# Layer norm by batch-norm statistics and per-tile ScalarE scaling, with ScalarE's row fetches split 8, 24, 24, 8

## The edit

The order of the first loads is x's first block, then dst. For each block of 20 tiles VectorE takes batch-norm statistics per tile instead of sums, centring and squares. ScalarE applies scale, shift and relu tile by tile for four blocks; VectorE does scale and shift for the fifth, whose relu ScalarE takes with the bf16 cast. GpSimd no longer multiplies; it writes the low part in bf16 itself. VectorE's order of table work and normalising is rearranged. In the passes over the edges ScalarE fetches 8, 24, 24 and 8 rows ahead of the stores of parts 0, 1, 2 and 3, where it fetched 24, 24, 16 and none.

```diff
-            sp.dma_start(dst_a, dst.rearrange("(p j) -> p j", p=FP_)).then_inc(s_dsta, 16)
             for n in range(XB):
                 at = slice(n * XT, (n + 1) * XT)
                 node_dma(sp, X[:, at, :], x_v[:, at, :], s_xblock[n])
+                if n == 0:
+                    sp.dma_start(dst_a, dst.rearrange("(p j) -> p j", p=FP_)).then_inc(s_dsta, 16)
...
# GpSimd
-                    pool.tensor_tensor(X[:, at, :], X[:, at, :],
-                                       rstd[:, at].unsqueeze(2).to_broadcast([NP, LT, D]), ALU.mult) \
-                        .then_inc(s_scaled, 1)
...
-                    pool.tensor_tensor(X[:, at, :], X[:, at, :], Hs[:, at, D:2 * D], ALU.subtract).then_inc(s_r2, 1)
+            for n in range(LB):
+                at = slice(n * LT, (n + 1) * LT)
+                pool.wait_ge(s_mid, n + 1)
+                pool.tensor_tensor(Hs[:, at, 2 * D:3 * D], X[:, at, :], Hs[:, at, D:2 * D], ALU.subtract) \
+                    .then_inc(s_low, 1)
...
# ScalarE (the Square, Relu and three casts per slice of ten tiles are replaced by)
+            for n in range(XB):
+                at = slice(n * XT, (n + 1) * XT)
+                act.wait_ge(s_var, n + 1)
+                nc.scalar.activation(ln_a[:, at], ln_b[:, at], ACT.Sqrt, scale=1.0 / D,
+                                     bias=eps[0:NP, :]).then_inc(s_std, 1)
+                if n < ACT_BLOCKS:
+                    act.wait_ge(s_norm, n + 1)
+                    for t in range(n * XT, (n + 1) * XT):
+                        nc.scalar.activation(X[:, t, :], X[:, t, :], ACT.Relu, bias=shift[:, t:t + 1],
+                                             scale=rstd[:, t:t + 1]).then_inc(s_scaled, 1)
+                act.wait_ge(s_scaled, (n + 1) * XT)
+                for m in range(n * XT // LT, (n + 1) * XT // LT):
+                    at = slice(m * LT, (m + 1) * LT)
+                    nc.scalar.activation(Hs[:, at, 0:D], X[:, at, :], ACT.Relu).then_inc(s_hi, 1)
+                if n == 2:
+                    act.wait_ge(s_dst, 16)
+                    act.wait_ge(s_fread, 1)
+                    nc.scalar.copy(dst_f, dst_i).then_inc(s_dstf, 1)
+                if n >= 2:
+                    for m in range((n - 2) * XT // LT, (n - 1) * XT // LT):
+                        mid_part(m)
+                if n == 3:
+                    convert(0, -1, 0)
+                    convert(1, -1, 1)
+            for m in range(LB - 2 * (XT // LT), LB):
+                mid_part(m)
...
# VectorE
+            def block_stats(n):
+                at = slice(n * XT, (n + 1) * XT)
+                dve.wait_ge(s_xblock[n], 32)
+                for t in range(n * XT, (n + 1) * XT):
+                    nc.vector.bn_stats(stats[:, t, :], X[:, t, :]).then_inc(s_tst, 1)
+                dve.wait_ge(s_tst, (n + 1) * XT)
+                variance(at)
+
+            def block_scale(n):
+                scale_and_shift(slice(n * XT, (n + 1) * XT), n + 1)
+
+            def scale_tiles(n):
+                dve.wait_ge(s_norm, n + 1)
+                for t in range(n * XT, (n + 1) * XT):
+                    ts(X[:, t, :], X[:, t, :], rstd[:, t:t + 1], shift[:, t:t + 1], ALU.mult, ALU.add) \
+                        .then_inc(s_scaled, 1)
+
+            def first_rest(n):
                 at = slice(n * LT, (n + 1) * LT)
+                dve.wait_ge(s_hi, n + 1)
+                stt(out=X[:, at, :], in0=X[:, at, :], scalar=0.0, in1=Hs[:, at, 0:D], op0=ALU.max,
+                    op1=ALU.subtract).then_inc(s_r1, 1)
...
# VectorE's order: block_stats(0) before dst's first table; then block_scale(0), block_stats(1);
# block_scale(1) within the tables; then, before the work on `same`,
+            block_stats(2)
+            first_rest(0)
+            block_scale(2)
+            first_rest(1)
+            block_stats(3)
+            first_rest(2)
+            block_scale(3)
+            first_rest(3)
+            block_stats(4)
...
+            block_scale(4)
+            scale_tiles(4)
...
+            first_rest(4)
+            first_rest(5)
             members(0, -1, 0)
+            first_rest(6)
             split(0, 0)
+            for n in range(7, LB):
+                first_rest(n)
...
# the passes over the edges, ScalarE (ROWH = (3, 3, 2), ROWA = (1, 3, 3, 1), in groups of RN = 8 rows)
                     for b in range(PARTS):
-                        if b < ROWB:
-                            fetch_rows(act, mybir.EngineType.Activation, P // 2, s_rowA,
-                                       range(sum(ROWH[0:b]), sum(ROWH[0:b + 1])))
+                        fetch_rows(act, mybir.EngineType.Activation, P // 2, s_rowA,
+                                   range(sum(ROWA[0:b]), sum(ROWA[0:b + 1])))
                         store_states(k, i * PARTS + b, b, U, i * (PARTS * U) + b * U)
```

More of the change, by code:

```diff
@@ L57 @@
 ROWH = (3, 3, 2)
+ROWA = (1, 3, 3, 1)
 RH = 8
@@ L69 @@
 XB = 5
+ACT_BLOCKS = 4
 EPS = 1e-5
@@ L271, in gnn_kernel @@
         s_same = sem("s_same")
-        s_cen = sem("s_cen")
-        s_sq = sem("s_sq")
         s_var = sem("s_var")
@@ L282, in gnn_kernel @@
         s_low = sem("s_low")
-        s_sq2 = sem("s_sq2")
+        s_tst = sem("s_tst")
         s_dsta = sem("s_dsta")
@@ L680, in _ @@
             rows_of(1, -1, 1)
[L681 to L684, removed]
-                    pool.tensor_tensor(X[:, at, :], X[:, at, :],
-                                       rstd[:, at].unsqueeze(2).to_broadcast([NP, LT, D]), ALU.mult) \
-                        .then_inc(s_scaled, 1)
-                if n >= 3:
-                    at = slice((n - 3) * LT, (n - 2) * LT)
-                    pool.wait_ge(s_mid, n - 2)
-                    pool.tensor_tensor(X[:, at, :], X[:, at, :], Hs[:, at, D:2 * D], ALU.subtract).then_inc(s_r2, 1)
+            for n in range(LB):
[3 more added lines that the diff above has]
+                    .then_inc(s_low, 1)
             def put_and_rows(b, h, odd):
@@ L754, in _ @@
         def _(act):
[L756 to L780, removed]
             def convert(b, h, odd):
@@ L786, in convert, with mid_part @@
                     nc.scalar.copy(sdf[odd][:, :, :], sdg[odd][:, :, :]).then_inc(s_conv, 1)
+            def mid_part(n):
+                at = slice(n * LT, (n + 1) * LT)
+                act.wait_ge(s_r1, n + 1)
+                nc.scalar.copy(Hs[:, at, D:2 * D], X[:, at, :]).then_inc(s_mid, 1)
+            for n in range(XB):
[24 more added lines that the diff above has]
+                mid_part(m)
             def evacuate(b, h, odd):
@@ L801, in evacuate @@
                     nc.scalar.copy(total[odd][:, :], total_ps).then_inc(s_tcopy, 1)
-            convert(0, -1, 0)
-            convert(1, -1, 1)
             blocks(act, evacuate)
@@ L831, in split_messages @@
                         at = slice((n - 2) * LT, (n - 1) * LT)
-                        act.wait_ge(s_r2, LB * k + n - 1)
+                        act.wait_ge(s_r2, LB * (k - 1) + n - 1)
                         nc.scalar.copy(ml_parts[:, at, 1, :], sq[n % 2]).then_inc(s_low, 1)
@@ L893, in _ @@
             groups(act, store_x, batch_norm)
-            act.wait_ge(s_var, LB + 1)
+            act.wait_ge(s_var, XB + 1)
             nc.scalar.activation(ln_a[:, :], ln_b[:, :], ACT.Sqrt, scale=1.0 / D,
                                  bias=eps[0:NP, :]).then_inc(s_std, 1)
-            act.wait_ge(s_norm, LB + 1)
+            act.wait_ge(s_norm, XB + 1)
             def second_norm(g, s, i):
@@ L1133, in scale_and_shift @@
                     op1=ALU.mult).then_inc(s_norm, 1)
-            def centre(n):
-                at = slice(n * LT, (n + 1) * LT)
[L1138 to L1142, removed]
+            def block_stats(n):
[13 more added lines that the diff above has]
+            def first_rest(n):
+                at = slice(n * LT, (n + 1) * LT)
+                dve.wait_ge(s_hi, n + 1)
+                stt(out=X[:, at, :], in0=X[:, at, :], scalar=0.0, in1=Hs[:, at, 0:D], op0=ALU.max,
+                    op1=ALU.subtract).then_inc(s_r1, 1)
             dve.wait_ge(s_const, CONSTS)
@@ L1149, in _ @@
             link(ts(ramp_t[:, :], ramp_p[:, 0:2 * TILES], -0.5 * TILES - 0.5, None, ALU.add))
+            block_stats(0)
             dve.wait_ge(s_dsta, 16)
@@ L1161, in _ @@
                    of.unsqueeze(2).to_broadcast([FP_, FJ, P]), ALU.is_equal).then_inc(s_foh, 1)
-            centre(0)
+            block_scale(0)
+            block_stats(1)
             marks, upto_c, chunk_r, chunk_c, after, node_c, is_last, put_c = early
@@ L1181, in _ @@
             dve.sem_inc(s_tabs, 1)
+            block_scale(1)
             dve.wait_ge(s_tabT, 1)
@@ L1476, in _ @@
             variance(slice(0, TILES))
-            scale_and_shift(slice(0, TILES), LB + 1)
+            scale_and_shift(slice(0, TILES), XB + 1)
             def copy_transposed(g, s, i):
```

## What the kernel has to compute

```python
h = jnp.maximum(_layernorm(x, axis=-1), 0.0)        # x: 12500 nodes x 96, f32
x = x + _L0_gnn_ref(h, edge_index, ...)             # 400,000 edges, sorted by dst
h = jnp.maximum(_layernorm(x, axis=-1), 0.0)
x = x + _L1_gnn_ref(h, edge_index, edge_attr_32, ...)

def _layernorm(x, axis=-1, eps=1e-05):
    m = jnp.mean(x, axis=axis, keepdims=True)
    v = jnp.var(x, axis=axis, keepdims=True)
    return (x - m) / jnp.sqrt(v + eps)

# _L0_gnn_ref: mean of h[src] over the edges of each dst (segment sums), two products, batch norm, relu
# _L1_gnn_ref: two passes of
def _egnn_conv(x, src, dst, edge_attr, W_msg, W_edge, W_root, b):
    msg = x[src] @ W_msg + edge_attr @ W_edge
    agg = jax.ops.segment_max(msg, dst, num_segments=x.shape[0])
    agg = jnp.where(jnp.isneginf(agg), 0.0, agg)
    return agg + x @ W_root + b
```

## The kernel as it stood

| | |
|---|---|
| time, median of 3 (lowest to highest) | 10440.64 us (10437.68 to 10440.69) |
| the profiled execution's own time | 10437.26 us |
| its span | 10435.5 us |
| PE busy | 8813.9 us (84%) |
| DVE busy | 6918.6 us (66%) |
| ACT busy | 2022.0 us (19%) |
| POOL busy | 6575.9 us (63%) |
| POOL gathers (L710) | 5736, busy 5502.1 us, 959 ns each |
| ACTq row fetches (L523) | 8320 |
| ACTq part stores (L814) | 520 |

### One profiled run, no edit

How to read it: one execution, slowest core, us unless ns; L and a number is a source line. 1 busy time by engine, 2 the same in 40 slices (tenths; PEclk the granted TensorE clock), 3 DMA queues, 4 the chain that set the end, 5 groups by cost and what they waited for, 6 DMA issues and landing times. The chain is left out here.

```text
span 10435.5 us, 243710 instructions
## 1 busy us (share of the span) xinstructions
PE 8813.9 (84%) x61627; PEld 5912.6 (57%) x61627; DVE 6918.6 (66%) x15581; ACT 2022.0 (19%) x3256; POOL 6575.9 (63%) x6345
## 2 busy tenths in 40 slices
PE   4999999998788888888888885888888888888882
PEld 4999999997444444544444443444444444444441
DVE  7999999997755565565565564555555555565554
ACT  5777777776200000000000002000000000000000
POOL 3333333331577777777777777777777777777776
PEclk9999999999899999999999995989898889999896
DMA  1000000001233333333333332333333333333332
GB/s 39 12 13 12 12 13 13 12 13 44 80 100 102 100 101 101 100 99 101 100 101 99 102 100 75 99 96 99 95 95 97 95 97 95 96 97 97 95 98 78
DMA packets 536959, 801.11 MB, mean 77 GB/s; under 512 B 233087, under 2 KB 365125, under 8 KB 536326
## 3 DMA queue, kind: packets, MB, share of 16 engines
q0 software_dynamic: 201920, 313.12, 15.1%
q10 hardware_dynamic: 91808, 310.46, 7.7%
q1 hardware_dynamic: 242850, 174.21, 6.3%
HBM read 470.75 MB, written 327.92 MB: 77 GB/s over the span
## 5 line engine op out<-in xcount | busy, mean ns | idle before, releaser
L710 POOL DMA_INDIRECT lower<-table,idx x5736 | 5502.1, 959 | 2123.2 <-issue 1741.1
L1063 PE MATMUL psum<-arena,work 125*128 125x384 bf16 x19200 | 3504.5, 349 | 778.9 <-DVE work L1358 778.9
L1063 PEld LDWEIGHTS psum<-arena,work 125*128 125x128 bf16 x19200 | 1975.8, 104 | 2380.5 <-DVE work L1358 908.6
L1388 DVE TENSOR_TENSOR lower<-lower,psum 128x384 f32<-128x384 f32 x1564 | 770.5, 547 | 2697.1 <-issue 1267.1
L1396 DVE SCALAR_TENSOR_TENSOR lower<-lower,mask 128x96 f32<-128x96 f32 x5728 | 1836.8, 321 | 204.2
L1044 PE MATMUL psum<-We,lower 128*128 128x384 f32 x3124 | 1204.7, 533 | 408.7 <-DVE lower L1388 399.5
L809 ACT ACTIVATE mask<-same 128x12 f32 (+1 forms) x522 | 71.5, 206 | 7302.0 <-issue 3707.9
L699 POOL DMA_INDIRECT sums_dram<-total,sidx x123 | 302.1, 2456 | 1459.6 <-ACT total L801 1445.3
L1258 DVE TENSOR_TENSOR lower<-ramp_p,arena 128x4096 bf16<-128x4096 bf16 x492 | 1126.1, 2289 | 62.4 <-PE psum L959 41.5
L1044 PEld LDWEIGHTS psum<-We,lower 128*128 128x128 f32 x3124 | 628.2, 207 | 822.5 <-DVE lower L1388 374.7
L959 PE MATMUL psum<-lower 128*128 128x100 bf16 x15744 | 1053.3, 208 | 9.8 <-DVE lower L1258 8.8
(11 more groups left out here) (222 smaller groups left out, 4733.0 us busy)
## 6 DMA issues: line engine op xcount, KB each, us to landing
states<-lower ACTq DMA_DIRECT2D x520, 576.0 KB
lower<-table SPq DMA_DIRECT2D x8320, 0.4 KB
lower<-table ACTq DMA_DIRECT2D x8320, 0.4 KB
lower<-in_ea_main SPq DMA_DIRECT2D x520, 192.0 KB
lower<-table,idx POOLq DMA_INDIRECT x5736
srcbc<-in_src_pe SPq DMA_DIRECT2D x384, 62.5 KB
XA<-in_x SPq DMA_DIRECT2D x10, 840.0 KB
idx<-in_src SPq DMA_DIRECT2D x520, 6.0 KB
```

Source lines behind the costliest of these rows:

```text
L710: pool.indirect_dma_start(out=gbuf[b][:, n, :], out_offset=None, in_=table[:, :], in_offset=bass.IndirectOffsetOnAxis(ap=idx[b][:, n:n + 1 ...
L1063: last = nc.tensor.matmul(to, one_hot[e][j][:, r, :], of, start=g == 0 and m == 0, stop=g == PG - 1 and m == 2)
L1388: tt(rows, rows, bank[b % 2 * QG + q][:, 0:n * D], ALU.add).then_inc(s_qadd[k], 1)
```

## On the chip

The kernel needs nearly the same time, 0.28% less.

The changed kernel took 10410.46 us (median of 8 runs, 10403.95 to 10423.65) against 10440.59 us of the kernel before: ratio 0.9972, 95% interval 0.9962 to 0.9981. It is faster by 30 us, and the interval runs from 20 to 40 us. Both times lie in the predicted range of 10396 to 10431 us.

The account below looks back on a forecast made before the run. GpSimd's gathers were taken to limit the edge passes, and the prologue, mostly limited by ScalarE, to be on the path. 10440.6 - 27 (earlier sums) - 2 (last rounds) = about 10412 us, range 10396 to 10431 us.

Parts of the forecast that it names:

- 27 us of head start: Prologue: TensorE's first sums start about 27 us earlier than 137.5 us, and all that follows moves with them.
- dst's arrival and ScalarE's pace: Prologue: new sequence starts at 31 us, when dst arrives; from about 40 us ScalarE limits, 80 tiles at 0.383 us each.
- 57 us of work: Prologue, ScalarE: 80 tiles (31 us), 20 slices of 1.0 us, dst's cast of 2.8 us and small work, to about 103 us.
- the one-hots for them are ready by then: Prologue's end: VectorE's one-hots for the first sums are ready by about 110 us.
- first sums at 110 us: Prologue's end: GpSimd's six remaining low parts bring TensorE's first sums to about 110 us.
- 2.0 us or more: Prologue, after the fifth block: time of each of the six low parts left to GpSimd.
- GpSimd never waits for a store: Passes over the edges: storing parts 0 to 2 up to some 9 us earlier gains nothing, since GpSimd never waits for stores.
- nothing from a round: Passes over the edges: GpSimd's 44 gathers make the 55.6 us round, so the new row split gains nothing per round.
- slack: Passes over the edges: VectorE's 12 us wait for fetched rows does not set the round.
- 1 or 2 us from the last round of each pass: Passes over the edges: the last round of each pass gains 1 or 2 us from the new split.
- The risk named: Stores and fetches beside other gathers: 0.01 us more on each of 5736 costs 57 us, about 10470 us; slower 0.05.

## Afterwards

### Why the prediction was right: direction, range and main cause, with three steps off

**The main cause.** The prediction was 10412 us, because a shorter prologue would let TensorE's neighbour sums start 27 us earlier and all that follows would move with it. The measured time was 10410.5 us against 10440.6. The prologue changed alone was worth 14.8 and 13.4 us in two separate timings (ratio 0.9986, interval 0.9977 to 0.9995, both times). The row split changed alone was worth nothing (10441.2 against 10437.6 us, interval 0.9993 to 1.0011). The traces show the sums starting at 117.9 us instead of 137.5 us, and from there to the first gather 2560.2 us instead of 2559.3: the 19.7 us gained go through that stage to within 1 us. The new prologue is thus the main cause, and the only part of the change whose gain is shown. The whole change measured 30.1 us on the first occasion and 21.2 us on the second.

That the first time fell 1.5 us from the forecast is luck. The forecast added 27 us of head start and 2 us of last rounds; the traces show 19.7 us of head start and a loss in the last round of pass 2, and about 10 us of the 30.1 have no known cause. The range of 10396 to 10431 us held both times.

**Right: dst's arrival and ScalarE's pace.** I took the dst table to start at 31 us behind x's first block instead of at 27.9 us; it started at 31.9. The 80 tiles on ScalarE were put at 0.383 us each and took 0.363. ScalarE set the pace of the first four blocks: its scaling of block 0 began at 40.9 us and that of the fourth block at 75.7 us. Its last high part of the fifth block ended at 96.6 us, 55.7 us after it had begun, where the sum had 57 us of work.

**Off: "the one-hots for them are ready by then", first sums at 110 us.** The sums started at 117.9 us. I had the six low parts left to GpSimd after the fifth block at "2.0 us or more" each and VectorE's one-hots unhindered. The low parts ended at 116.0 us and the one-hots, which came last, at 117.7. The two engines hold each other up: GpSimd's last four took 3.04 us each, VectorE's last three differences 2.27 us instead of 1.10 on average, and the first two one-hots 4.03 and 3.57 us instead of 2.29 and 1.82. With GpSimd's last four differences left out, all of VectorE's were back at the short times and the sums started at 110.2 us. This end of the prologue was a term of the sum set too small by some 8 us, so the head start was 19.7 us and not 27. Four undisturbed low parts of 1.95 us each would have taken GpSimd from 103.9 to 111.7 us, an estimate, so some 6 of the 7.7 us are contention. The trace of the kernel before had shown it: of two like differences of VectorE the one beside GpSimd's work took 2.75 us, the other 1.09.

```profile
117.26 1.09 DVE L1221 SCALAR_TENSOR_TENSOR XA<-XA,arena 125x960 f32<-125x960 f32 x1
...
117.42 2.58 POOL L685 TENSOR_TENSOR XA<-XA,rstd 125x960 f32<-125x960 f32 x1 [1.56 <-DVE rstd L1217]
118.28 2.75 DVE L1221 SCALAR_TENSOR_TENSOR XA<-XA,arena 125x960 f32<-125x960 f32 x1
```

The Trainium skill, "SBUF — State Buffer", section "SBUF: two separate sides", states that VectorE and GpSimd share a pair of ports as an exclusive lock, which a VectorE operation with two SBUF inputs contends for with a GpSimd operation that reads SBUF; the longer times of both engines here agree with that.

**Off: "GpSimd never waits for a store".** I read this from pass 1, between 4000 and 6000 us, and carried it over to pass 2. There GpSimd stood 109 us in 34 rounds of the kernel before for stores of finished parts. The step was wrong, yet the conclusion (nothing from a round) nearly held. SyncE walks through one sequence in each round of pass 2 (a round has parts 0 to 3, and the twelfth column of part 3 is fetched row by row), as this timeline of the changed kernel shows:

```profile
8535.52 0.26 SPq L613 DMA_DIRECT2D srcbc<-in_src_pe  x1
...
8536.04 0.36 SPq L535 DMA_DIRECT2D idx<-in_src  x1
...
8540.05 0.94 POOL L705 DMA_INDIRECT lower<-table,idx  x1 [2.63 <-DMA idx<-in_src]
...
8542.58 0.36 SPq L535 DMA_DIRECT2D idx<-in_src  x1
...
8572.78 3.30 ACTq L523 DMA_DIRECT2D lower<-table  x8
...
8575.47 7.32 SPq L523 DMA_DIRECT2D lower<-table  x16
...
8584.91 1.48 DVE L1401 TENSOR_TENSOR lower<-lower,psum 128x384 f32<-128x384 f32 x3 [20.98 <-issue]
```

SyncE can load the indices of part 3 only behind its load of source numbers (8535.5 us), which waits for VectorE's tile arithmetic after part 3's maximum; GpSimd gets them 4 us later. After that SyncE makes its own 64 row fetches, and part 3's maximum of the next round waits for the last of them. ScalarE's last fetches do not hold it up: they were issued by 8576.1 us, SyncE's by 8582.8, and VectorE went on with part 3 at 8584.9 (the profile names no releaser of that wait, hence "issue"). In the kernel before the three marks of such a round were 8589.9, 8597.7 and 8599.7 us. Under either split ScalarE is done 7 to 8 us ahead of SyncE, and the change left SyncE's loop alone. VectorE's wait for fetched rows, called slack in the prediction from pass 1, is on this loop in pass 2. That the loop sets the round is read from the timelines; no run changed it. With the rows split anew on the old prologue, the waits for stores fell to 3.4 us, those for indices rose to 118 us, and the time stayed where it was.

**Off: "1 or 2 us from the last round of each pass".** In pass 1 the last round shows no gain (67.7 to 68.6 us from the last load of row numbers to the first fetch of last edges in all eight traces). That of pass 2 got longer. In it SyncE fetches all 64 rows at a stretch. In the kernel before those ended at 10275.3 us and ScalarE's last 16 at 10276.9 us, and VectorE went on with part 3 at 10278.1 us, 36.0 us after the fetches began. In the changed kernel VectorE went on 38.4 us after they began (10225.9 us), since ScalarE's last 8 fetches now stand behind a store that stands behind 24 fetches:

```profile
10246.63 11.64 ACTq L523 DMA_DIRECT2D lower<-table  x24
...
10258.32 0.38 ACTq L813 DMA_DIRECT2D states<-lower  x1
10259.99 3.20 ACTq L523 DMA_DIRECT2D lower<-table  x8
10264.37 1.48 DVE L1401 TENSOR_TENSOR lower<-lower,psum 128x384 f32<-128x384 f32 x3 [18.63 <-DMA lower<-table]
```

Between the same two marks, pass 2 took 64.4 to 64.9 us in the three traces with 24 fetches first and 67.5 to 67.9 us in the five with 8 first: 3 us lost, once.

**What did not happen.** The risk named, 0.01 us more on each of 5736 gathers from stores that fall elsewhere, did not show in the times. The profiled execution did have gathers of 962 ns on average against 959, and its pass 1 was 9.5 us longer. Six other traces of changed kernels, with the rows split either way, had pass 1 within 3640.7 to 3644.0 us (3639.5 in the kernel before). The rest belongs to that one execution.

**What stays open.** The head start of 19.7 us is neither the 30.1 us of the first timing nor the 13.4 and 14.8 us of the prologue alone. On the same occasion the whole change was 7.8 us faster than the prologue alone. The new prologue with the new row split and dst loaded first was 2.4 us faster than the prologue alone timed beside it, though its sums started 4.9 us later, which points the same way. Yet on the old prologue the same row split made no difference. The rounds of pass 2 were 0.04 to 0.38 us shorter in every trace with 8 fetches first, but the last round lost 3 us of that, single executions of one program differ by 8 to 20 us, and the intervals of the ratios are 19 us wide. Whether the row split is worth some microseconds beside the new prologue is not settled.

### What to carry to other kernels

Read the waits in each pass and not in one: two passes of the same code had different limits (rounds of 55.8 and 58.6 us on average), and a wait that one engine shows can be taken away whole and come back under another name when something else sets the round (here, as the timelines read, a loop through a third engine). Where VectorE and GpSimd both work from SBUF, sum them as if they took turns, and look there first when a last step is late. Put a transfer that unlocks hidden work ahead of a long one, and check what becomes of the long one: here 0.9 MB first cost dst 4 us and let the sums start 4.8 us earlier.

### What the runs showed of the hardware

A load of x's block (840 KB over 112 partitions and 97.5 KB over 13) landed by 6.9 us when issued first, but only by 32.4 us when issued right behind dst's load of 1562.5 KB over 125 partitions, although both were issued within about 2 us. Being second in the queue cost it some 25 us, while dst lost only 4 us by being second. The Trainium skill, "DMA: Bandwidth & Descriptors", section "Why a DMA increments its semaphore by 16 and not by 1", states that a transfer is spread over the largest number of engines, 16 at most, that divides the slowest dimension of both sides; for 125 partitions that would be 5, an estimate by that page. The numbers fit it: from 7 to 24 us the 16 engines together moved 204 to 208 GB/s in the kernel before, some 13 an engine, so that dst's 1.6 MB on 5 of them would take about 25 us, an estimate, and dst landed at 27.9 us. A block of x that is spread over all engines would then have to wait for those 5. No run here tells the engines apart, so this is not shown.

Where VectorE and GpSimd both had work without a pause, they took turns. With GpSimd busy, VectorE's last two differences took 2.91 and 2.90 us each, against 1.15 us for the first of the three, nearly done when GpSimd began, and 1.10 with GpSimd's left out. GpSimd's four took 2.56, 2.86, 2.87 and 4.00 us, against 1.95 us each (3.90 us for two) for the pair ahead of them. From 103.9 us, where GpSimd began, to the end of the second one-hot at 117.7 us is 13.8 us; the undisturbed times of what ran there add up to 14.1 (four of 1.95, two of 1.10, 2.29 and 1.82). Two operations from the middle of it, timed singly:

```profile
104.54 2.91 DVE L1153 SCALAR_TENSOR_TENSOR XA<-XA,arena 125x960 f32<-125x960 f32 x1
...
106.40 2.86 POOL L685 TENSOR_TENSOR arena<-XA,arena 125x960 bf16<-125x960 f32 x1
```

Where VectorE had only single steps, it alone paid. Beside the pair of GpSimd from 97.9 us, neither of which was slowed, a 128x128 step of VectorE took 1.91 us, and the same step 0.30 us at 121.9 us:

```profile
97.85 3.90 POOL L685 TENSOR_TENSOR arena<-XA,arena 125x960 bf16<-125x960 f32 x2 [8.17 <-ACT arena L760]
98.04 1.91 DVE L1246 SCALAR_TENSOR_TENSOR arena<-arena 128x128 f32<-128x128 f32 x1
...
121.89 0.30 DVE L1246 SCALAR_TENSOR_TENSOR arena<-arena 128x128 f32<-128x128 f32 x1
```
